# Last expert's rows: gather the sums, join on VectorE and scatter to the output, instead of adding in DRAM and copying out

**Trace summary.** The page is one execution under the profiler, slowest core; times in us unless marked ns, Lnnn a source line. Parts: engine busy times, 40 slices in busy tenths (PEclk is TensorE's granted clock), DMA queues, the critical chain, the costliest instruction groups (busy, mean ns, idle before and its releaser), DMA issues.

```text
span 598.1 us, 11064 instructions
## 1 busy us (share of the span) xinstructions
PE 468.1 (78%) x2629; PEld 246.3 (41%) x2630; DVE 350.3 (59%) x676; ACT 248.3 (42%) x390; POOL 185.4 (31%) x407
## 2 busy tenths in 40 slices
PE   1157876769988889306899999999999999999830
PEld 0134543325544444203355455454454545555410
DVE  4959993338777766551565837657384673844400
ACT  0659991124333333201544636256272552722200
POOL 5573001244555555420122232124222332232120
PEclk9998997779999999756799999999999999999975
DMA  4202323777878885305575976949769597345566
GB/s 155 36 12 70 101 72 102 250 219 219 231 213 210 211 247 145 141 5 208 175 216 153 282 204 197 314 115 312 167 209 305 129 308 177 71 87 116 139 155 198
DMA packets 41182, 102.83 MB, mean 172 GB/s; under 512 B 8988, under 2 KB 17934, under 8 KB 40974
## 3 DMA queue, kind: packets, MB, share of 16 engines
q1 hardware_dynamic: 27694, 69.84, 36.5%
q0 software_dynamic: 9280, 31.50, 24.0%
q10 hardware_dynamic: 4176, 1.11, 0.9%
HBM read 75.12 MB, written 28.42 MB: 173 GB/s over the span
## 4 chain that ended last, share of the span: by engine, by line
PE 41%; DVE 16%; DMA 14%; issue 10%; POOL 8%; ACT 5%; SPq 2%; POOLq 1%; ACTq 0%; DVEq 0%
PE psW L1325 16%; PE psA L1348 15%; DMA arena<-rows,gidx 10%; PE psT L1168 4%; PE psW L1185 3%; DVE bn L718 2%; DMA xin<-x 2%; POOL nwt L434 2%; DVE xTs L883 2%; DVE xTs L911 2%; POOL nwt L433 1%; DMA acc<-xb,dest_i 1%; DVE arena L1025 1%; PE psW L1335 1%; ACT xTs L536 1%
## 5 line engine op out<-in xcount | busy, mean ns | idle before, releaser
L1325 PE MATMUL psW<-arena,xTs 128*128 (+1 forms) x576 | 132.7, 388 | 3.7 <-DVE xTs L1093 3.6
L1348 PE MATMUL psA<-arena,xTs 128*128 (+1 forms) x576 | 128.2, 379 | 1.7 <-DVE xTs L1120 1.7
L1325 PEld LDWEIGHTS psW<-arena,xTs 128*128 128x128 f16 x576 | 56.5, 100 | 69.9 <-issue 7.5
L1348 PEld LDWEIGHTS psA<-arena,xTs 128*128 128x128 f16 x576 | 56.2, 98 | 64.5 <-DVE xTs L1120 1.9
L1209 PE MATMUL psA<-arena,xTs 128*128 128x512 f16 x240 | 60.7, 405 | 11.7 <-DVE xTs L911 9.1
L513 POOL DMA_INDIRECT acc<-xb,dest_i x24 | 42.1, 1754 | 83.2 <-ACT xb L673 83.2
L1133 DVE SCALAR_TENSOR_TENSOR arena<-staging,arena 128x1024 f32 x56 | 65.4, 1219 | 1.7 <-issue 1.2
L673 ACT ACTIVATE xb<-xln,ents 128x1024 f32<-128x1024 f32 x24 | 27.5, 1145 | 86.6 <-DMA acc<-xb,dest_i 35.0
L682 ACT ACTIVATE arena<-staging 128x1024 f32 (+1 forms) x56 | 54.5, 1046 | 20.4 <-PE psA L1348 13.2
L1209 PE MATMUL psW<-arena,xTs 128*128 128x512 f16 x240 | 55.9, 386 | 7.9 <-DVE xTs L911 7.9
L1185 PE MATMUL psW<-arena,xTs 128*128 x256 | 38.4, 300 | 19.8 <-issue 17.8
(11 more groups left out here) (158 smaller groups left out, 589.4 us busy)
## 6 DMA issues: line engine op xcount, KB each, us to landing
staging<-w1u SPq DMA_DIRECT2D x32, 512.0 KB, 5.2
staging<-w2u SPq DMA_DIRECT2D x32, 512.0 KB, 5.9
xb<-bias SPq DMA_DIRECT2D x10, 512.0 KB, 6.0
xb<-x POOLq DMA_DIRECT2D x10, 512.0 KB, 5.8
acc<-arena SPq DMA_DIRECT2D x10, 512.0 KB, 3.7
rows<-staging SPq DMA_DIRECT2D x10, 512.0 KB, 5.6
out<-acc SPq DMA_DIRECT2D x9, 512.0 KB, 5.7
arena<-staging SPq DMA_DIRECT2D x64, 64.0 KB, 2.4
```

Source lines behind the costliest of these rows:

```text
L1325: ins = pe.matmul(psH, xsT[:, part, k, :], slot[:, wpart, k // 2, cols], start=(k == 0 and part == 0 and wpart == 0), stop=(k == KB - 1 an ...
L1348: ins = pe.matmul(psA[:, b, :], hT[:, part, f, :], slot[:, wpart, 4 + f, b * HALF:(b + 1) * HALF], start=(f == 0 and part == 0 and wpart = ...
```

**Timings so far.**

- median of 3 runs: 600.21 us (598.29 to 600.37)
- profiled execution: 599.96 us, span 598.1 us
- PE busy: 468.1 us (78%)
- DVE busy: 350.3 us (59%)
- ACT busy: 248.3 us (42%)
- POOL busy: 185.4 us (31%)
- chain that ended last: PE 41%, DVE 16%, DMA 14%, issue 10%, POOL 8%, ACT 5%
- adds to `acc` (L513): 24, 42.1 us busy on POOL, 1754 ns each
- `sum_y` (L1110): 24, 29.3 us busy on DVE, 1222 ns each
- copies `out<-acc`: 10; nine of 512 KB, median 5.7 us to landing

**Reference program.**

```python
x = x + gnn(layernorm(x), edge_weight)            # x @ W.T + bias, W of 1024x1024 scattered from 21250 edges
h = layernorm(x)
logits = h @ router_w.T                            # 8 experts
val, idx = top_k(logits, 2); gate = softmax(val)
y_e = gelu(h @ w1[e].T + b1[e]) @ w2[e].T + b2[e]  # 1024 -> 512 -> 1024, exact gelu
x = x + sum over the two chosen e of gate * y_e
```

**Change tried.** For the last expert, the tile of sums so far is gathered from `acc` into SBUF (`take_sofar`), VectorE computes the base `gate * bias2 + sofar` and then `psum * gate / 64 + base` (`finish_y`), and GpSimd scatters the result straight to the output (`put_rows`); padded entries fall out by a bounds check. ScalarE's `gated` is left out for these tiles. The copies of `acc` to the output are released by the tiles of the expert before the last, and the scatters wait for all ten copies. The last expert is given at least two tiles. The spare rows of `acc` are filled from `x` at the start, and the loops of GpSimd, ScalarE and VectorE over the tiles are split in two.

```diff
@@ -67,7 +67,8 @@
 
 CAP = N // P * P + 2 * P
 DUMP = E * CAP
-TILES_MAX = (2 * N + E * (P - 1)) // P
+
+TILES_MAX = (2 * N + E * (P - 1)) // P + 1
 TMAX = 32
 UNITS = 8
 RING = UNITS // 2
@@ -155,7 +156,9 @@
         xln = sb("xln", [P, D], F32)
         ysum = xln[:]
         xln2 = sb("xln2", [P, D], F32)
-        wsum = xln2[:]
+
+        sofar = xln2[:]
+        base = xin[:, 0, :]
         xTs = sb("xTs", [P, 3, 2, KB, P], F16)
         xT = xTs[:, 0:2]
         x2T = xTs[:, 2]
@@ -217,6 +220,10 @@
         ents = sb("ents", [P, 8, 4], I32)
         gidx = sb("gidx", [P, 1], I32)
         dest_i = sb("dest_i", [P, 1], I32)
+        dest_o = sb("dest_o", [P, 1], I32)
+        last_more = sb("last_more", [1, 1], I32)
+        gate_c = sb("gate_c", [P, 1], I32)
+        gate64 = sb("gate64", [P, 1], F32)
 
 
         psA = ctx.enter_context(nc.psum_tensor("psA", [P, 2, HALF], F32))
@@ -242,7 +249,7 @@
                        rws_done lists_set mcum_zero gidx_done
                        lo_done hi_done ents_in xs_in xs_done l1_done hsum_done gelu_done hhi_done hlo_done
                        ht_done ht_copied l2_done rows_hi
-                       ysum_done y_done dest_done y_added out_done
+                       ysum_done y_done dest_done y_added out_done sofar_in gate_copied base_done dest_o_done
                        xsT_copied c_edge c_rng c_st c_ln c_rt c_rk c_tab""".split():
             s[name] = sem(name)
         S = s
@@ -317,6 +324,8 @@
             sp.dma_start(kdest[:], ci).then_inc(S["consts_in"], 16)
             sp.dma_start(rw[:], router).then_inc(S["biases_in"], 16)
             sp.dma_start(lists, cl).then_inc(S["lists_set"], 16)
+
+            sp.dma_start(acc[N:N + P, :], x[0:P, :]).then_inc(S["lists_set"], 16)
 
             def load_x(t):
                 sp.wait_ge(S["xln_done"], t - 1)
@@ -394,13 +403,13 @@
 
             sp.wait_ge(S["needed_done"], 1)
             with sp.Fori(0, TILES - 1) as t:
-                tiles_needed = sp.value_load(needed[0:1, bass.ds(t, 1)], min_val=E - 1, max_val=TILES_MAX)
+                tiles_needed = sp.value_load(needed[0:1, bass.ds(t, 1)], min_val=E - 2, max_val=TILES_MAX)
                 sp.wait_ge(S["y_added"], 16 * tiles_needed)
                 start = within(P * t, 0, N - P)
                 sp.dma_start(out[bass.ds(start, P), :], acc[bass.ds(start, P), :]).then_inc(S["out_done"], 16)
             start = P * (TILES - 1)
             sp.wait_ge(S["y_added"], 16 * sp.value_load(needed[0:1, TILES - 1:TILES],
-                                                        min_val=E - 1, max_val=TILES_MAX))
+                                                        min_val=E - 2, max_val=TILES_MAX))
             sp.dma_start(out[start:N, :], acc[start:N, :]).then_inc(S["out_done"], 16)
             sp.wait_ge(S["out_done"], 16 * TILES)
 
@@ -475,7 +484,7 @@
                         w = 8 * j + k
                         pool.tensor_copy(codeW[:, GRP * w:GRP * w + GRP, :], codeD[:, bass.ds(first, GRP), :]
                                          ).then_inc(S["codeW_done"], 1)
-            pool.wait_ge(S["lists_set"], 16)
+            pool.wait_ge(S["lists_set"], 32)
             pool.wait_ge(S["wlow_done"], BANKS)
             tiles(gnn_tile)
 
@@ -513,10 +522,46 @@
                 pool.indirect_dma_start(acc, bass.IndirectOffsetOnAxis(ap=dest_i[:, 0:1], axis=0), yout, None,
                                         compute_op=ALU.add).then_inc(S["y_added"], 16)
 
-            with pool.Fori(0, last) as i:
+            rest = pool.value_load(last_tile[0:1, E - 2:E - 1], min_val=E - 2, max_val=TILES_MAX - 2) + 1
+            more = pool.value_load(last_more[0:1, 0:1], min_val=1, max_val=CAP // P)
+
+            def take_sofar(i, nth):
+
+                pool.tensor_copy(gate_c[:], ents[:, bass.ds(i & 7, 1), 2:3].rearrange("p a n -> p (a n)")
+                                 ).then_inc(S["gate_copied"], 1)
+                pool.tensor_copy(dest_i[:], ents[:, bass.ds(i & 7, 1), 1:2].rearrange("p a n -> p (a n)")
+                                 ).then_inc(S["dest_done"], 1)
+                pool.wait_ge(S["dest_done"], i + 1)
+                pool.sem_inc(S["pool_passed"], 1)
+                pool.indirect_dma_start(sofar, None, acc, bass.IndirectOffsetOnAxis(ap=dest_i[:, 0:1], axis=0)
+                                        ).then_inc(S["sofar_in"], 16)
+
+            def put_rows(i, nth):
+
+                pool.wait_ge(S["sofar_in"], 16 * nth + 16)
+                pool.wait_ge(S["y_added"], 16 * i)
+                pool.sem_inc(S["pool_passed"], 1)
+                pool.tensor_copy(dest_o[:], dest_i[:]).then_inc(S["dest_o_done"], 1)
+                pool.wait_ge(S["dest_o_done"], nth + 1)
+                pool.wait_ge(S["ysum_done"], i + 1)
+                pool.sem_inc(S["pool_passed"], 1)
+                pool.indirect_dma_start(out, bass.IndirectOffsetOnAxis(ap=dest_o[:, 0:1], axis=0), yout, None,
+                                        bounds_check=N - 1, oob_is_err=False).then_inc(S["y_added"], 16)
+
+            with pool.Fori(0, rest) as i:
                 gather(i + 3)
                 add_rows(i)
-            add_rows(last)
+            with pool.Fori(0, more) as nth:
+                i = rest + nth
+                gather(i + 3)
+                pool.wait_ge(S["y_added"], 16 * rest)
+                pool.sem_inc(S["pool_passed"], 1)
+                take_sofar(i, nth)
+                pool.wait_ge(S["out_done"], 16 * TILES)
+                put_rows(i, nth)
+            take_sofar(last, more)
+            put_rows(last, more)
+            pool.wait_ge(S["y_added"], 16 * last + 16)
 
 
         @block.scalar
@@ -685,7 +730,8 @@
             gelu(0)
             high_rows(1)
             split_high_units(0, range(RING))
-            with act.Fori(0, last) as i:
+            def tile_of(i, gate):
+
                 e, _, first_tile = experts_of(act, i)
                 gelu(i + 1)
                 high_rows(i + 2)
@@ -698,8 +744,14 @@
                 act.sem_inc(S["act_passed"], 1)
                 with act.If(first_next):
                     split_high_units(e_next, range(RING))
-                gated(i)
-            gated(last)
+                if gate:
+                    gated(i)
+
+            rest = act.value_load(last_tile[0:1, E - 2:E - 1], min_val=E - 2, max_val=TILES_MAX - 2) + 1
+            with act.Fori(0, rest) as i:
+                tile_of(i, True)
+            with act.Fori(rest, last) as i:
+                tile_of(i, False)
             act.wait_ge(S["ents_in"], 16 * (last + 4))
             act.sem_inc(S["act_passed"], 1)
 
@@ -966,7 +1018,7 @@
                 if t >= 2:
                     dve.wait_ge(listed[h], 32 * (t // 2))
                 c_rk.start(t)
-                c_rk.inc(dve.tensor_copy(before[0:1, t:t + 1], psK[0:1, E - 1:E]))
+                c_rk.inc(dve.tensor_copy(before[0:1, t:t + 1], psK[0:1, E - 2:E - 1]))
                 c_rk.link(dve.tensor_tensor(pos[:, 0, :], psK[:, 0:E], k32[:, S_EB:S_EB + E], ALU.add))
                 c_rk.inc(dve.tensor_tensor(pos[:, 1, :], pos[:, 0, :], pick[:, 0, :], ALU.mult))
                 c_rk.link(dve.tensor_tensor(pos[:, 2, :], pos[:, 0, :], pick[:, 1, :], ALU.mult))
@@ -1063,8 +1115,10 @@
             T_(dve.tensor_scalar(cnti[:], counts, float(P - 1), None, ALU.add))
             T_(dve.tensor_scalar(cnti[:], cnti[:], 7, None, ALU.arith_shift_right))
             T_(dve.tensor_scalar(cnts[:, 2, :], cnti[:], 1.0, None, ALU.max))
+            T_(dve.tensor_scalar(cnts[:, 2, E - 1:E], cnts[:, 2, E - 1:E], 2.0, None, ALU.max))
+            c_tab.inc(dve.tensor_scalar(last_more[:], cnts[:, 2, E - 1:E], -1.0, None, ALU.add))
             T_(dve.tensor_tensor_scan(cnts[:, 4, :], cnts[:, 3, :], cnts[:, 2, :], 0.0, ALU.mult, ALU.add))
-            c_tab.inc(dve.tensor_scalar(before[:, TILES:TILES + 1], counts[:, E - 1:E], 1.0, None, ALU.max))
+            c_tab.inc(dve.tensor_scalar(before[:, TILES:TILES + 1], counts[:, E - 2:E - 1], 1.0, None, ALU.max))
             c_tab.inc(dve.tensor_scalar(last_tile[:], cnts[:, 4, :], -1.0, None, ALU.add))
             ti = k32[0:1, S_IT:S_IT + TMAX]
             T_(dve.tensor_tensor(tt[:, 0], ti.unsqueeze(2).to_broadcast([1, TMAX, E]),
@@ -1083,7 +1137,7 @@
                                      ALU.mult, ALU.add).then_inc(S["table_done"], 1)
             T_(dve.tensor_scalar(needed[:], before[:, 1:TILES + 1], float(P - 1), None, ALU.add))
             T_(dve.tensor_scalar(needed[:], needed[:], 7, None, ALU.arith_shift_right))
-            dve.tensor_scalar(needed[:], needed[:], cnts[:, 4, E - 2:E - 1], None, ALU.add).then_inc(S["needed_done"], 1)
+            dve.tensor_scalar(needed[:], needed[:], cnts[:, 4, E - 3:E - 2], None, ALU.add).then_inc(S["needed_done"], 1)
 
 
             last = dve.value_load(last_tile[0:1, E - 1:E], min_val=E - 1, max_val=TILES_MAX - 1)
@@ -1110,6 +1164,22 @@
```

(30 more changed lines are left out.)

**Forecast.** The last 46 us were taken as bound by a transfer chain. First join 562.7, two further turns of some 12 us, last join near 587, scatter landing near 593 against 598.1: 5 us less, so 595.5 us, range 590 to 603.

**Effect.** Slower: a run takes 0.98% more time than it did.

| | before | after |
|---|---|---|
| median | 599.99 us (4 runs) | 605.56 us (4 runs, 605.03 to 606.03) |
| profiled span | 598.1 us | 604.0 us |
| PE busy | 468.1 us | 474.6 us |
| DVE busy | 350.3 us | 355.0 us |
| ACT busy | 248.3 us | 244.6 us |

The kernel became slower by about 1%: the ratio is 1.0098, with a 95% interval of 1.0076 to 1.012. The forecast was 595.5 us.

What follows compares the result with a forecast made beforehand.

Steps and rivals of the forecast that it cites:

- the sum: Forecast's timeline of the end: first gather near 560, base and join 562.7, last join near 587, last scatter landed near 593.
- Taking the last copies off the end: Three copies behind the last add leave the end; last landing near 593 against 598.1, 5 us less.
- The starting point: In the last 46 us the old kernel is bound by a chain of transfers, not by the matmuls.
- The price of moving the copies forward: Copies after expert 6 start about 552.5, done by 560; first gather, slowed by them, issued about 554, lands near 560.
- The turns of the last tiles: Scatter, next tile's gather, base and join: some 12 us for each further tile, last join near 587.
- the terms named: Per further tile: 0.6 us to scatter, 1.6 issuing it, 1.5 entries and gather issue, 4.6 landing, 2.5 on VectorE.
- The way to a slower kernel that was named: Each gather behind a scatter takes 8 to 9 us, waiting VectorE delays TensorE's hidden copy: about 604 us; slower 0.16.

**Why the prediction was wrong.**

The forecast was 595.5 us, with the end of the trace about 5 us earlier than before; the measured time was 605.56 us, and the trace ended at 604.0 against 598.1.

- **Main cause, and the step that failed: the closing DRAIN of GpSimd.** The forecast took the landing of the last scatter, near 593, for the end of the program and set it against the end of the trace before, 598.1. In the trace it landed at 596.8, and then GpSimd's DRAIN ran for 6.86 us with nothing beside it, up to 604.0. Before, SyncE's copies were the last thing (597.8), its own DRAIN took 7 ns, and GpSimd's had ended at 593.2 under them. The change made GpSimd the engine that ends last, which no term of the sum held. With the kernel before made to end on GpSimd by one wait, and nothing else touched, the ratio to the kernel before was 1.0144 (607.62 us), with a DRAIN of 6.60 us in the open. With the final wait of the changed kernel moved from GpSimd to SyncE, so that the DRAIN ran in part beside the last scatter, the ratio was 1.0040 (601.04 us) and not 1.0098. In the two traces this term alone turns 1.0 us gained into 5.9 us lost.
- **Taking the last copies off the end.** The forecast had 5 us here; all data had landed 1.0 us earlier than before, although the changed trace was 0.9 us behind before the first copy. The tail did shrink: from the end of VectorE's last step on the last tile to the last landing it took 23.5 us before (574.3 to 597.8) and 4.2 us after (592.6 to 596.8), 19.3 us less. But that last step itself came 18.3 us later, where the forecast, with the last join near 587, had 12.7.
- **The starting point was misread.** The prediction says that in its last 46 us the old kernel is bound by transfers and not by the matmuls. The chain that ended last goes through TensorE up to 565.5, so that this holds for the last 33 us only. Up to there TensorE set the pace, with a sum on VectorE every 11.7 us. After the change the gathers and joins set it, and the first join ended at 569.5 where the step that it replaces had ended at 555.4. The add that lands before 552.43 is also that of the last tile but three. The chain of the kernel before, from its last TensorE piece on (start us, us, what):

```profile
560.34 5.19 PE psA L1348 x24
...
565.83 1.24 DVE xln L1110
...
569.32 7.42 DMA acc<-xb,dest_i
```

- **The price of moving the copies forward was mis-sized.** The forecast took the time at which the last add of expert 6 (the expert before the last) lands, 552.4, from the old trace, where no copy ran beside it. Now four copies run beside it: it was issued 1.2 us later (547.14 against 545.96), took 9.8 us where 6.3 us was usual, and GpSimd went on at 557.26. Of the 1.2 us, 0.9 stood there before the first copy. The first gather was issued at 558.40 where 554 was forecast, and with the last copies beside it took 8.0 us where 6 was forecast; the later ones took 4.5 and 4.3. The copies themselves were done at 567.4 and not by 560, a delay that cost nothing in itself, as the first join ended at 569.5. That join had been forecast for 562.7. With the ten copies left out, adds and gathers took 6.2 and 4.4 us, the first join ended at 560.4, and the ratio to the kernel before was 0.9968 and not 1.0098, 7.8 us less. So the time that the copies cost at the end was largely paid again in front.
- **The turns of the last tiles were right in their total.** Two further turns (scatter, gather of the next tile's sums, base, join) were forecast at some 12 us each, of which the terms named add up to 10.8, and took 12.6 and 10.5 us (joins ending at 569.5, 582.1 and 592.6). Two terms were off and offset each other nearly: the scatter kept GpSimd busy for 1.0 us and not 1.6, and VectorE took 3.1 us from the landing to the end of the join and not 2.5. The last scatter landed 4.2 us behind the last join, where 5 to 6 us was forecast. The miss on the landing of the last byte is thus 3.7 us: 6.8 us at the first join, 1.2 us given back in the turns and 1.9 us on the scatter.
- **The way to a slower kernel that was named** (about 604 us, because every gather takes 8 to 9 us and TensorE is held back) gives nearly the measured time and was not the cause. Only the first gather took 8.0 us. TensorE was held back, 9.30 us idle ahead of the second layer of tile 22 (the last but one), but the last join did not wait for it: the second layer of tile 23 ended at 589.5, and the base, which needs the gather, was ready only at 591.0.

The Trainium skill's page "Perfetto Trace Analysis", section "DMA Instruction — SWDGE (GPSIMD)", says that the profiler's end of such an instruction is the last descriptor written and not the data moved. The trace agrees: the scatter is busy for 1.00 us and lands 3.2 us after its issue.

Still open: why GpSimd's DRAIN took 14.5 us before, when it began with the last add just reached. The add's own instruction ended at 580.5, and the 12.7 us from there to 593.2 are not the 6.6 us that it took once the add had landed. So a fixed length counted from the last instruction does not fit every trace. The add landed at 589.8 (578.92 + 10.9), 3.4 us ahead of the DRAIN's end. A DRAIN that works for some us, waits for the last landing and then works for 3.4 us more would fit all the traces; no run tests this. Which work the DRAIN does was not tried either.

**What to carry to other kernels.**

Before moving the last work of a kernel to another engine, look at the closing instructions of each engine, which don't count as busy. Here GpSimd needed 6.6 to 6.9 us to close once its transfers had landed. Where it began to close without waiting for them, 7.9 us passed from the start of its last transfer's instruction to the end of the DRAIN with a scatter (590.50 to 598.4), and 14.2 us with an add among copies (578.92 to 593.2); the old kernel's copies on SyncE hid this. And take the durations of transfers from a stretch with the same neighbours as they will have after the change: here 9.8 us and not 6.3 us for an add, 8.0 us and not 4.5 us for a gather. Ask also what sets the pace ahead of the work that is moved: here it was TensorE, and the chain of gathers and joins put in its place began 14 us late (569.5 against 555.4).

**What the runs showed of the hardware.**

GpSimd's closing DRAIN took 6.86 us in the changed kernel, the same without its copies, and 6.60 us in both variants of the kernel before that let its transfers land first; GpSimd's DRAIN at the start of the kernel before took 0.17 us. With the last scatter still under way the closing one ended 6.9 us after that instruction. The Trainium skill's page "VectorE: DVE Perf Modes", section "The DRAIN you can't avoid", gives about 12 ns, on all five engines, for the DRAINs of the preamble and postamble that the runtime adds. The closing ones here stand at a line of the kernel itself, so they need not be the ones that the page means. SyncE's, with 7 ns, is of that size; GpSimd's is over 500 times as long.

TensorE's clock fell while it waited. In the windows of the changed kernel (from:to, us, busy us and count of PE, PEld, DVE, ACT and POOL, granted clock, DMA share, GB/s):

```profile
555.00:560.50 5.50, 5.50 (x31) 2.71 (x29) 0.00 (x0) 0.00 (x0) 1.27 (x3) 1.00 0.62 210
560.50:570.50 10.00, 0.76 (x7) 0.52 (x5) 3.23 (x4) 0.00 (x0) 0.39 (x2) 0.73 0.44 144
570.50:575.50 5.00, 4.95 (x12) 1.88 (x13) 2.61 (x3) 2.16 (x3) 3.35 (x6) 0.51 0.53 178
575.50:579.00 3.50, 3.24 (x21) 1.61 (x19) 0.00 (x0) 0.00 (x0) 0.02 (x1) 1.00 0.67 196
```

TensorE was busy up to 561, then nearly idle for the 9.30 us in which it waited for the first join. The granted clock was 0.51 in the next 5 us, the lower level of 1.2 GHz, and then 1.00, 2.4 GHz. The second layer of tile 22 took 7.74 us where it had taken 5.34 us at the upper level. The Trainium skill's page "TensorE: Matmul & The Clock Gate", section "What's actually happening", says that the clock is halved by default and that activity releases it, with only two levels; the trace agrees. Here it cost nothing, as the tile's base came later still.
